# Weights of the next half prepared a quarter at a time, between the slots of the summing stretch

**Profiler page.** One profiled execution on the slowest core, in us unless ns is written; L12 is line 12 of the kernel. 1 busy time (PEld: TensorE's weight loads), 2 busy tenths in 40 slices (PEclk: granted clock), 3 DMA queues, 4 the chain that ended last, 5 costly groups with the idle time before them and its releaser, 6 DMA issues. The chain is left out here.

```text
span 1981.0 us, 26631 instructions
## 1 busy us (share of the span) xinstructions
PE 1792.5 (90%) x8000; PEld 1463.7 (74%) x8001; DVE 800.6 (40%) x1210; ACT 597.6 (30%) x692; POOL 799.7 (40%) x890
## 2 busy tenths in 40 slices
PE   6999999999999898998989989996899849887994
PEld 5888888888888676876868868884677648665883
DVE  8853410001003444434444444543656565244440
ACT  2310111111113333333423424332433224243330
POOL 0017777767775655554323323431000003543221
PEclk9999999999999999998989989998798859898997
DMA  5232333332225655555565656666554138798655
GB/s 199 103 111 74 87 93 92 92 111 87 69 72 189 200 181 183 181 195 182 167 202 201 205 201 223 204 214 228 198 178 170 72 136 251 181 250 209 191 127 146
DMA packets 126911, 319.77 MB, mean 161 GB/s; under 512 B 23006, under 2 KB 23381, under 8 KB 126733
## 3 DMA queue, kind: packets, MB, share of 16 engines
q1 hardware_dynamic: 78444, 183.45, 26.3%
q0 software_dynamic: 46928, 132.47, 24.4%
q10 hardware_dynamic: 1440, 2.62, 0.4%
HBM read 226.92 MB, written 96.49 MB: 163 GB/s over the span
## 5 line engine op out<-in xcount | busy, mean ns | idle before, releaser
L748 PE MATMUL ps_y<-w_hi,xT_lo 128*128 128x512 f32 x1600 | 630.9, 394 | 8.1 <-DVE w_lo L556 2.5
L749 PE MATMUL ps_y<-w_lo,xT_hi 128*128 128x512 f32 x1600 | 625.9, 391 | 0.0
L750 PE MATMUL ps_y<-w_hi,xT_hi 128*128 128x512 f32 x1600 | 625.9, 391 | 0.0
L696 DVE SCALAR_TENSOR_TENSOR msg<-msg,winv,part_hi 128x1024 f32 x176 | 225.7, 1282 | 431.5 <-ACT part_hi L514 431.4
L496 ACT ACTIVATE y_out<-ps_y 128x512 f32<-128x512 f32 x200 | 119.3, 597 | 815.8 <-PE ps_y L750 721.0
L748 PEld LDWEIGHTS ps_y<-w_hi,xT_lo 128*128 128x128 f32 x1600 | 302.4, 189 | 78.7 <-issue 11.1
L750 PEld LDWEIGHTS ps_y<-w_hi,xT_hi 128*128 128x128 f32 x1600 | 301.9, 189 | 64.0
L749 PEld LDWEIGHTS ps_y<-w_lo,xT_hi 128*128 128x128 f32 x1600 | 302.3, 189 | 62.4
L419 POOL DMA_INDIRECT msg<-y_scratch,row_idx x176 | 190.3, 1081 | 384.6 <-PE ps_u L793 330.6
L514 ACT ACTIVATE part_hi<-msg,winv 128x1024 fp32r x176 | 193.8, 1145 | 133.6 <-PE ps_u L793 75.9
L352 POOL DMA_INDIRECT slot_scratch<-rec_buf,scat_idx x160 | 203.9, 1274 | 62.9 <-issue 44.8
(11 more groups left out here) (243 smaller groups left out, 2072.5 us busy)
## 6 DMA issues: line engine op xcount, KB each, us to landing
y_scratch<-y_out SPq DMA_DIRECT2D x190, 256.0 KB, 2.1
w_stage<-w_all SPq DMA_DIRECT2D x80, 512.0 KB, 5.5
e_stage<-w SPq DMA_DIRECT2D x64, 512.0 KB, 5.2
u_scratch<-u_sb SPq DMA_DIRECT2D x20, 512.0 KB, 3.0
sum_scratch<-x SPq DMA_DIRECT2D x11, 512.0 KB, 3.0
u_sb<-u_scratch SPq DMA_DIRECT2D x10, 512.0 KB, 3.6
u_rows<-u_scratch SPq DMA_DIRECT2D x10, 512.0 KB, 5.0
y_root<-y_scratch SPq DMA_DIRECT2D x10, 512.0 KB, 5.8
```

What stands on the lines that cost most here:

```text
L696: nc.vector.scalar_tensor_tensor(m, m.bitcast(F32), winv[:, ds(g, 1)], part_hi[:, j, :].bitcast(F32), ALU.mult, ALU.subtract)
L748: nc.tensor.matmul(ps_y[:, (half * T + t) % 4, :], lo, w_hi[half][:, k, :], start=(k == 0), stop=False)
L749: nc.tensor.matmul(ps_y[:, (half * T + t) % 4, :], hi, w_lo[half][:, k, :], start=False, stop=False)
L750: i = nc.tensor.matmul(ps_y[:, (half * T + t) % 4, :], hi, w_hi[half][:, k, :], start=False, stop=(k == KT - 1))
```

**Starting point.**

| what | before |
|---|---|
| median of three runs | 1983.34 us (1982.37 to 1985.83) |
| the profiled execution: its time | 1982.67 us |
| the profiled execution: its span | 1981.0 us |
| PE busy | 1792.5 us, 90% of the span |
| VectorE busy | 800.6 us, 40% |
| ScalarE busy | 597.6 us, 30% |
| GpSimd busy | 799.7 us, 40% |
| mean granted TensorE clock | 0.942 of full speed |

**Task.**

```python
msgs = x[src]
out = x @ root + bias
for r in range(weight.shape[0]):          # 8 edge types
    mask = (edge_type == r).astype(x.dtype)
    sums = jax.ops.segment_sum(msgs * mask[:, None], dst, num_segments=n)
    cnt = jax.ops.segment_sum(mask, dst, num_segments=n)
    mean = sums / jnp.maximum(cnt, 1.0)[:, None]
    out = out + mean @ weight[r]
```

**Modification.** From the twelfth half's successor on, the weights of a half are no longer loaded, rounded and subtracted as one block of four quarters. SyncE issues one quarter's load after the store of tiles 3, 5, 7 and 9; ScalarE rounds one quarter after the copies of tiles 1, 3, 5 and 7 of the half before the one that uses it; VectorE subtracts one quarter at tiles 2, 4, 6 and 8. The block forms stay where they were for the halves before. The amount of work is the same.

```diff
@@ SyncE
-                    def load_w(u, half):
-                        for q in range(4):
+                    def load_w(u, half, parts=range(4)):
+                        for q in parts:
...
                         for half in range(2):
-                            if u + 1 < UNITS:
-                                load_w(u + 1, half)
                             for t in range(T):
                                 s = (u * 2 + half) * T + t
                                 store_tile(u, half, t)
+                                if u + 1 < UNITS and t in (3, 5, 7, 9):
+                                    load_w(u + 1, half, (t // 2 - 1,))
@@ ScalarE
                             for t in range(T):
                                 copy_tile(u, half, t)
+                                n = u * 2 + half + 1
+                                if 2 * GA + 1 < n < 2 * UNITS and t in (1, 3, 5, 7):
+                                    split_hi(n, 1 - half, parts=(t // 2,))
                                 s = (u * 2 + half) * T + t
                                 if s + 1 in at:
                                     slot(act, at[s + 1], kept, scale)
-                            if u + 1 < UNITS:
-                                split_hi(u * 2 + half + 2, half)
@@ VectorE
-                    def split_lo(n, half):
-                        for q in range(4):
+                    def split_lo(n, half, parts=range(4)):
+                        for q in parts:
...
                         n = s // T + 1
-                        if s % T == 2 and 2 * GA < n < 2 * UNITS:
+                        if s % T == 2 and n == 2 * GA + 1:
                             split_lo(n, n % 2)
+                        if s % T in (2, 4, 6, 8) and 2 * GA + 1 < n < 2 * UNITS:
+                            split_lo(n, n % 2, (s % T // 2 - 1,))
```

**Outcome.** New time over old: 0.9712, so faster.

The changed kernel takes 1926.5 us (median of 4 runs, 1923.76 to 1929.06) against 1983.14 us (median of 4, 1982.37 to 1985.83). The ratio is 0.9712, with a 95% interval of 0.9695 to 0.9729: faster by 2.9%. The profiled execution's span went from 1981.0 to 1926.1 us, and the mean granted clock from 0.942 to 0.952.

The account below looks back on a forecast made before the run. The prediction took TensorE to set the pace in the summing stretch, except for a few stalls. Stalls worth 59 us less 5 us for small pieces gave 54 us, hence 1929 us, with a range of 1917 to 1945.

Parts of the forecast that it names:

- The stalls go: Summing stretch: TensorE's 44.7 us of waits for selections and ScalarE's 86.0 us for y_out stores were expected to go.
- the link: SyncE's four loads wait for VectorE's subtractions ahead of the stores; ScalarE lacks a y_out buffer, scaling comes late, TensorE waits.
- A stall costs more than its wait: TensorE, summing stretch: the granted clock falls too, so 44.7 us of waits were scaled to 59 us.
- 10.5 / 7.9: TensorE, 80 us windows: one 7.9 us wait costs 46 matmuls (305 against 351), which are 10.5 us.
- The small pieces: Every second slot: about 1 us on ScalarE, 1.16 us on VectorE, mostly hidden; 5 us left for slots with less slack.
- The strongest opposite case: No slack: pieces reach TensorE in some 8 halves, 70 us, or last subtraction too late; near 1994 us; slower: chance 0.03.

**Why the prediction was right.**

**The main cause** is the place of the weight loads among the stores of SyncE. Before, four loads stood ahead of a half's first store, waited there for VectorE's subtractions, and then went ahead of that store with 2 MB; ScalarE had no free output buffer, the slot's scaling behind its copy came late, and TensorE waited. With the four loads as one block moved behind the fourth tile's store, and nothing else changed, the kernel took 1933.93 us against 1979.93 us: 46 us of gain by the medians, where the whole change gave 57 (1983.14 to 1926.5).

**The stalls go.** The forecast joined TensorE's 44.7 us of waiting for selections to ScalarE's 86.0 us of waiting for stores, and said both would vanish. They are 1.8 us and none. The forecast read the link from one half. The trace before shows it in six of the eight halves: ScalarE's long waits end at 691.33, 773.12, 847.22, 929.97, 1011.93 and 1165.03 us, and each time TensorE's long wait ends 3.6 to 4.5 us later, at 694.96, 776.74, 851.70, 933.59, 1015.56 and 1168.65 us. The seventh wait of either list is short (0.76 and 0.20 us) and has no partner, so that both lists count 7 is chance. The link was also shown by experiment, from both sides. With the rounding and subtracting in quarters but the loads still ahead of the stores, the stalls stayed (37.1 us, 1970.38 us). With one quarter's load put back ahead of the stores, part of them came back (21.0 us, 1955.16 us).

**A stall costs more than its wait.** The forecast scaled 44.7 us of waits by 10.5 / 7.9, from matmuls counted in two windows of 80 us, and came to 59 us. The stretch got 56.0 us shorter: 43.55 us less idle time of TensorE and 12.45 us less busy time for the same 3104 matmuls. The second part is the clock: after a stall TensorE did 6 matmuls in 2 us at a granted clock of 0.50, its 1.2 GHz level, instead of 11 at 1.00. It had waited 8.25 us before that. After the shortest of the long waits, 3.30 us, the clock read 0.50 too, but only once the matmuls had begun again. In the changed kernel the stretch's clock is 1.00. The Trainium skill, "TensorE: Matmul & The Clock Gate", section "Part 1: The HAM clock gate", says that the throttled rate is the default and activity releases it; the 0.50 that begins in the idle time of 8.25 us and outlasts it agrees.

**The small pieces stay hidden.** The forecast left 5 us for the quarters' own work between the slots: about 1 us of rounding on ScalarE and 1.16 us of subtracting on VectorE, in every second slot. All idle time of TensorE left in the stretch is 3.55 us, 1.8 us of it waits for selections. A rounding of 1.05 us was followed by 1.57 us of ScalarE waiting for GpSimd anyway, so that piece lay in slack. The strongest opposite case, all pieces reaching TensorE for 70 us or the last quarter's subtraction ending too late, did not come about: TensorE did not wait in the stretch for any quarter's subtraction.

**The sum** was 59 - 5 = 54 us and 1929 us; measured were 56.6 us and 1926.5 us. Two small misses point opposite ways: the stalls cost about 3 us less than forecast, and the pieces hardly anything. That the forecast came within 2.5 us owes a little to that luck; the mechanism does not.

**What the forecast did not separate** is SyncE's standing still from the number of loads ahead of the store. With one quarter's load instead of four ahead of the first store, and the rest as in the changed kernel, the time was 1955.16 us: SyncE stood still nearly as long (134.0 against 143.3 us), and TensorE's wait was about half of that before (21.0 us). Most of what the other three loads added was the store's later issue, 3.82 us behind the first load instead of 0.43 us, with three more waits for a subtraction in it. The store's own way was less different: it freed its buffer 7.5 us after its issue behind four loads (839.68 to 847.22) and 6.25 us behind one (755.25 to 761.50), against a median of 2.1 us to landing over all stores. The Trainium skill, "DMA: Bandwidth & Descriptors", section "Queues, rings and completion order", says that a DMA engine takes the descriptors of one ring in order. The long way of a store behind loads agrees with that; that it shrank so little with three loads fewer is not explained by it.

**Still open:** whether the quarters on ScalarE and VectorE add anything once the loads are moved. The loads alone gave a ratio of 0.9747 [0.9715, 0.9779], the whole change 0.9712 [0.9695, 0.9729]: the intervals overlap, though the traces' stretches differ by 6.6 us (724.6 against 718.0) in favour of the whole change.

**What to carry to other kernels.**

A queue engine that issues transfers in program order makes every transfer wait for what the one ahead of it waits for. Here that cost 46 us of 1979.93 us. Put a prefetch that waits for a late consumer behind the stores that free buffers the compute engines need now. What splitting it into pieces adds stayed open here. When TensorE's waits are counted up, compare matmuls per window with and without a wait: here 43.55 us of idle time took a further 12.45 us in clock.

**What was not expected of the hardware.**

A store of 256 KB behind a single load of 0.5 MB freed its buffer only 6.25 us after its issue (755.25 to 761.50), not much sooner than the 7.5 us behind four loads (839.68 to 847.22), while the median over all stores is 2.1 us to landing. Over all long waits of ScalarE for such a store it was 4.6 to 7.4 us behind one load (seven waits), 5.3 to 8.5 us behind two that were issued 1.1 us apart (seven, with the quarters on ScalarE and VectorE alone) and 7.1 to 8.9 us behind four (six). Most of what fewer loads won lay in SyncE's list: the store followed the first load after 0.43 us instead of 3.82 us. What held that store was not tried. A load by itself takes 5.5 us at the median from issue to landing, and of the 1.64 MB that were moved from 754.8 to 761.5 us, 0.57 MB belonged to another queue than SyncE's.
